# Attention with a mixture of experts on 8 cores: own tokens first, the others in two parts, GpSimd's scaling in halves, new orders

## The chip, the cores and the metric

The kernel runs as one program on the 8 cores of one Trainium2 chip. No core talks to another: each loads its own inputs and stores its own share of the output. The metric is the device time of the slowest core in microseconds (us); lower is better.

## The reference

What is computed, for x of shape (2, 1024, 128):

```
xn = layernorm(x)
s  = attention(xn)          # 16 heads of 8, query i sees keys j <= i, softmax, output projection
g  = silu(moe(xn))          # 8 experts, the 2 best by softmax(xn @ Wr), weights renormalised
# an expert: (relu(xn @ Wg) * (xn @ Wu)) @ Wd, with Wg, Wu (128, 256) and Wd (256, 128)
out = x + s * g
```

All inputs are float32.

## The kernel before

Four cores share a batch of 1024 tokens. Core j of a batch owns every fourth token, 256 in all, and computes queries, experts and output for these; keys and values it computes for all 1024. The tokens come as 8 blocks of 128 (`BLOCKS`); each block begins with 32 of the core's own tokens (`OWN`), so that the own tokens of the turned activations `xn_t` are the first 32 columns of each block of 128.

**Front.** The sync engine (SP) issues all loads in the order written: `x` in two halves, `front` (weights of queries and keys), `more` (weights of values, masks, router), four pieces of the gate and up weights `w_gu`. VectorE takes the statistics of all 8 blocks, ScalarE forms the root by `Ln` and `Exp`, VectorE refines it, and both normalise blocks (`ACT_BLOCKS` are ScalarE's). TensorE, which has run 72 small matmuls on the identity meanwhile, turns the blocks; the turned halves are copied to `xn_t`. Keys of half 0, queries, keys of half 1 and the router's logits follow. Keys and queries are split into three bfloat16 parts each ("high", "mid", "low": `high_k`, `cut`, `mid_k`, `low`, `again`), which DMAs then spread from `terms` into `rows`, the layout in which a head's products are summed.

**Main part.** For each of 4 groups of 4 heads there are five "a" units (scores of queries by keys, in `score_a`; for each, VectorE takes the maximum, named "top"), one split of the maxima in parts (`split_max`), a turn of the maxima (`turn_max`) and their placing in `rows` ("place"), five "b" units (scores of keys by queries with the maximum already subtracted, `score_b`; for each ScalarE takes "exp"), and five "pv" units (`weigh`, probabilities by values). Between them stand 16 "up" steps of the experts (`up`, two float32 matmuls each; ScalarE copies the two results with "relu", GpSimd multiplies them in "hid"), the router's 20 small steps on VectorE (`router`, a generator that is advanced by `next`), the turn of its result (`turn_combine`), four "wide" spreads of it, GpSimd's "scale" of the hidden layer for each expert, and four "down" steps of two experts.

What sets the order is a table of numbers written out by hand. `AT` has a moment for each unit, `LAG` a delay for the step of another engine that follows it, and `schedule()` sorts all of it into one list `ORDER`. Each engine walks this list and issues what is its own, in that order; so each engine's instructions stand in a fixed order and wait for semaphores. In the table before, the router's steps are advanced two before each top (`ROUTES`) and four after each values unit (`VALUE_ROUTES`). The part ahead of `ORDER` is written out in each engine's program. At the end come the last turn of the weighed values, the output projection and the product with g.

Of the kernel before, what the change touches and what calls it, by code (L numbers as in the profile page):

```python
# [20 lines left out]
ALU = mybir.AluOpType  # L21
# [3 lines left out]
P = 128  # L25
CORES = 8
B, S, E = 2, 1024, 128
H, D = 16, 8
# [5 lines left out]
G = 4  # L34
# [16 lines left out]
FRONT = 2 * E + 2  # L51
MORE = 2 * E + 2 * P + EXPERTS
# [8 lines left out]
XN_BANKS = (0, 1, 5, 6)  # L61
# [3 lines left out]
ACT_BLOCKS = (3, 6, 7)  # L65
# [36 lines left out]
def spaced(first, last, count):  # L102
# [5 lines left out]
ROUTES, VALUE_ROUTES = 2, 4  # L108
# [3 lines left out]
    "values": [-21.60, -16.74],  # L112
    "up": [-21.71, -14.39, -13.56, -6.57, -5.16, -4.50, -1.42, 0.42, 2.21, 2.75,
           3.13, 5.70, 6.34, 6.58, 8.14, 9.43],
    "a": [-4.07, -2.08, 1.91, 2.29, 2.33, 3.51, 3.56, 7.00, 8.48, 9.00,
          9.87, 11.86, 12.10, 13.48, 14.39, 15.45, 17.78, 18.23, 19.04, 19.05],
    "turn_max": [5.80, 10.80, 15.85, 21.51],
# [4 lines left out]
    "turn_raw": [27.87, 67.41],  # L122
    "combine": [3.30],
    "wide": [4.43, 7.69, 9.06, 13.61],
    "scale": [5.90, 7.67, 15.76, 17.95, 26.67, 30.27, 32.85, 34.45],
    "down": [9.50, 18.62, 20.68, 23.92],
}

LAG = {"up": ("relu", 0.51, "hid", 3.38), "b": ("exp", 0.27), 
       "turn_max": ("place", 0.41), "turn_raw": ("context", 3.72),   # L130
       "down": ("sum", 0.26), "a": ("top", 0.49)}
GATE_AT = 24.73
# [27 lines left out]
def build(nc, x, front, more, w_gate_up, w_down, end, out):  # L160
    ctx = ExitStack()
    with ctx:
# [11 lines left out]
        own_copy = sb("own_copy", [P, TOK])  # L174
        front_sb = sb("front_sb", [P, FRONT])
        w_q, w_k, b_qk = front_sb[:, 0:E], front_sb[:, E:2 * E], front_sb[:, 2 * E:]
        more_sb = sb("more_sb", [P, MORE])
        w_v, b_v, masks_sb = more_sb[:, 0:E], more_sb[:, E:2 * E], more_sb[:, 2 * E:2 * E + 2 * P]
        w_router_sb = more_sb[:, 2 * E + 2 * P:]
# [56 lines left out]
        x_loaded = [sem(f"x_loaded{i}") for i in range(2)]  # L236
# [17 lines left out]
        var_ready = sem("var_ready")  # L254
        root_ready = sem("root_ready")
        scale_ready = sem("scale_ready")
# [59 lines left out]

        HB = BLOCKS // 2

        own_t = xn_t[:, :].rearrange("p (k s) -> p k s", s=P)[:, :, 0:OWN]

        def unit_used(what):

# [747 lines left out]
```

## Time and profile before

| | |
|---|---|
| median of 3 runs | 72.65 us (72.46 to 72.83) |
| time of the profiled execution | 72.43 us |
| its span, first to last instruction, slowest core (core 7) | 70.6 us |
| spans of the 8 cores | 70.2 to 70.6 us |
| TensorE busy (matmul) | 63.5 us, 90% |
| VectorE, ScalarE, GpSimd busy | 49.1, 40.1, 31.6 us |
| chain that ended last, by engine | TensorE 65%, VectorE 19%, DMA 5%, ScalarE 5% |

The time and the span are of the same execution; the 1.8 us between them lie outside the first and the last instruction. Shares of busy time are averages over the span. The engines are PE (TensorE), DVE (VectorE), ACT (ScalarE), POOL (GpSimd), and SP for the queue of DMAs; L12 is line 12 of the kernel.

### The profile page before, as it was taken

The numbers are of one execution on the slowest core, as the hardware profiler recorded it, in microseconds if no ns is written. First come the engines' busy times: TensorE is split into PE (matmuls) and PEld (weight loads), VectorE is DVE, ScalarE is ACT, GpSimd is POOL, SyncE is SP. The second block draws the span as 40 slices with busy tenths as digits, with TensorE's granted clock in tenths as the row PEclk, the third lists the DMA queues.
The fourth block names the chain that finished last, engine by engine and source line by source line (L and its number), as shares of the span: only waits on it lengthen the run. The fifth ranks groups of instructions, "written<-read, shape, count | busy, mean of one in ns | idle before, by whom it ended". The sixth has DMA issues, their size and how long they took to land.

```text
span 70.6 us, 2498 instructions; the slowest of 8 cores (70.2 to 70.6 us)
## 1 busy us (share of the span) xinstructions
PE 63.5 (90%) x1050; PEld 45.8 (65%) x1050; DVE 49.1 (69%) x139; ACT 40.1 (57%) x79; POOL 31.6 (45%) x45
## 2 busy tenths in 40 slices
PE   0999489998999999999999999999999999999800
PEld 0999365995858556686467666476777677867500
DVE  1057882889939999996494899898999400795440
ACT  5201575963973435768962686974042999693300
POOL 5999603460894740199966995760000000000020
PEclk9999999999999999999999999999999999999999
DMA  0698899308689999998870000000000000000001
GB/s 0 212 216 255 261 318 311 146 1 149 124 156 99 190 221 225 215 241 194 191 184 21 9 0 9 0 0 9 0 0 9 0 0 9 0 9 0 0 27 47
DMA packets 3610, 7.17 MB, mean 101 GB/s; under 512 B 400, under 2 KB 1680, under 8 KB 3600
## 3 DMA queue, kind: packets, MB, share of 16 engines
q1 hardware_dynamic: 3600, 7.02, 40.7%
q8 instruction: 8, 0.13, 0.7%
q14 instruction: 2, 0.02, 0.1%
HBM read 4.27 MB, written 0.13 MB: 62 GB/s over the span
## 4 chain that ended last, share of the span: by engine, by line
PE 65%; DVE 19%; DMA 5%; ACT 5%; issue 2%; ACTq 0%
PE ps L961 13%; PE ps L832 13%; PE ps L866 11%; PE ps L899 8%; PE ps L933 7%; DMA x_sb<-x 5%; DVE mx L721 5%; DVE bn L539 2%; PE ps L905 2%; DVE k_rest L566 2%; DVE terms L572 2%; PE ps L852 2%; PE ps L915 2%; ACT terms L466 2%; PE ps L806 2%
## 5 line engine op out<-in xcount | busy, mean ns | idle before, releaser
L721 DVE TENSOR_REDUCE mx<-ps 128x2 f32<-128x1024 f32 (+1 forms) x20 | 24.0, 1220 | 3.3 <-PE ps L905 2.3
L503 ACT ACTIVATE probs<-ps 128x1024 f32<-128x1024 f32 (+2 forms) x20 | 17.8, 938 | 8.9 <-PE ps L944 8.6
L832 PE MATMUL ps<-xn_t,w_gu 128*128 128x256 f32 x64 | 16.0, 388 | 0.4 <-ACT up_sb L496 0.4
L426 POOL TENSOR_TENSOR hid<-gate,up_sb 128x256 f32<-128x256 f32 x16 | 11.3, 727 | 5.6 <-ACT up_sb L496 5.4
L832 PEld LDWEIGHTS ps<-xn_t,w_gu 128*128 128x128 f32 x64 | 11.4, 190 | 2.8 <-ACT up_sb L496 0.8
L432 POOL TENSOR_TENSOR hid<-hid,wide_combine 128x512 f32<-128x512 f32 x8 | 10.0, 1275 | 5.0 <-ACT wide_combine L487 5.0
L961 PE MATMUL ps<-probs,v_all 128*18 128x256 f32 (+7 forms) x256 | 10.2, 288 | 0.0
L436 POOL TENSOR_TENSOR o_t<-gated,x_bias 128x128 f32<-128x128 f32 x1 | 0.5, 453 | 20.2 <-DVE gated L781 20.2
L495 ACT ACTIVATE gate<-ps 128x256 f32<-128x256 f32 x16 | 6.1, 383 | 5.4 <-PE ps L832 5.3
L789 PE MATMUL ps<-ident_h 128*128 128x128 bf16 x84 | 7.2, 264 | 1.8 <-POOL ident_h L398 1.7
L899 PE MATMUL ps<-rows 64*64 64x512 bf16 (+1 forms) x96 | 8.2, 354 | 0.1
L789 PEld LDWEIGHTS ps<-ident_h 128*128 128x128 bf16 x84 | 6.8, 123 | 2.0 <-POOL ident_h L398 1.7
L866 PE MATMUL ps<-hid,w_d 128*128 128x256 f32 x32 | 7.9, 391 | 0.0
L961 PEld LDWEIGHTS ps<-probs,v_all 128*18 128x18 f32 x256 | 5.4, 97 | 3.4 <-issue 1.0
L933 PE MATMUL ps<-rows 64*64 64x256 bf16 (+7 forms) x256 | 6.8, 226 | 0.0
L866 PEld LDWEIGHTS ps<-hid,w_d 128*128 128x128 f32 x32 | 5.7, 189 | 1.6 <-issue 0.9
L933 PEld LDWEIGHTS ps<-rows 64*64 64x64 bf16 x256 | 4.6, 107 | 2.4 <-issue 1.3
L496 ACT ACTIVATE up_sb<-ps 128x256 f32<-128x256 f32 x16 | 6.1, 384 | 0.0
L899 PEld LDWEIGHTS ps<-rows 64*64 64x64 bf16 x96 | 2.7, 105 | 3.8 <-issue 2.0
L944 PE MATMUL ps<-ident_h,masks_h 64*64 64x64 bf16 x128 | 4.4, 191 | 0.0
L905 PE MATMUL ps<-masks_h,ident_h 64*64 64x256 bf16 x64 | 4.2, 269 | 0.0
L736 DVE TENSOR_TENSOR z_t<-ps,z_t 128x256 f32<-128x256 f32 x3 | 1.3, 419 | 3.7 <-PE ps L866 3.7
(117 smaller groups left out, 75.0 us busy)
## 6 DMA issues: line engine op xcount, KB each, us to landing
w_gu<-w_gate_up SPq DMA_DIRECT2D x4, 512.0 KB, 9.2
rows<-terms SPq DMA_DIRECT2D x6, 320.0 KB, 6.8
w_d<-w_down SPq DMA_DIRECT2D x2, 512.0 KB, 8.5
x_sb<-x SPq DMA_DIRECT2D x2, 256.0 KB, 3.7
rows<-terms SPq DMA_DIRECT2D x4, 128.0 KB, 3.1
more_sb<-more SPq DMA_DIRECT2D x1, 260.0 KB, 6.0
end_sb<-end SPq DMA_DIRECT2D x1, 192.5 KB, 7.2
front_sb<-front SPq DMA_DIRECT2D x1, 129.0 KB, 3.6
```

Of the source, the lines that this page charges most:

```text
L426: nc.gpsimd.tensor_tensor(hid[:, s // FC, s % FC, :], gate[:, s % GATES, :], up_sb[:, s % GATES, :], ALU.mult).then_inc(hid_ready, 1)
L432: nc.gpsimd.tensor_tensor(hid[:, e, :, :], hid[:, e, :, :], wide_combine[:, e, :].unsqueeze(1).to_broadcast([P, FC, TOK]), ALU.mult)\
L495: nc.scalar.activation(gate[:, s % GATES, :], ps[:, UP_BANKS[s], 0:TOK], ACT.Relu)
L496: nc.scalar.activation(up_sb[:, s % GATES, :], ps[:, UP_BANKS[s], TOK:2 * TOK], ACT.Copy)\
L503: nc.scalar.activation(probs[:, n % PROBS, :, 0:B_COLS[u]], ps[:, pair:pair + 2, 0:B_COLS[u]], ACT.Exp, scale=SCALE).then_inc(exp_done, 1)
L721: nc.vector.tensor_reduce(found, scores, X, ALU.max).then_inc(a_used, 1)
L789: nc.tensor.matmul(ps[:, WARM_BANK, 0:P], ident_h[:, :], ident_h[:, :], start=True, stop=True)
L832: last = nc.tensor.matmul(ps[:, UP_BANKS[s], i * TOK:(i + 1) * TOK], w_gu[:, e, i, c * P:(c + 1) * P], own_t, start=True, stop=True)
L866: last = nc.tensor.matmul(turn_bank, w_d[:, e, f, :], hid[:, e, f, :], start=(e == experts[0] and f == 0), stop=(e == experts[-1] and f == ...
L899: last = nc.tensor.matmul(ps[c * HALF:(c + 1) * HALF, PAIR_OF[what] + r, at:at + keys], rows[pair_rows(r), g * G // 2 + c, own], rows[pair ...
L933: nc.tensor.matmul(ps[side * HALF:(side + 1) * HALF, pair + r, at:at + w], of[:, keys:keys + HALF], of[:, S + kb * OWN:], start=(i == 0 an ...
L961: last = nc.tensor.matmul(ps[h * SLOT:h * SLOT + VW, PV_BANK, kb * OWN:TOK], v_all[:, kb, g * G + h, 0:VW], probs[:, n % PROBS, h % 2, at: ...
```

## The change

It has five parts.

- **Loads.** The core's own 256 tokens come as a tensor of their own, `x_own` (128 KB), as blocks 0 and 1; the other 768 come as `x_others` in two pieces of 192 KB, blocks 2 to 4 and 5 to 7. The router's weights move from `more` to `front`, and the first piece of `w_gu` is issued ahead of `more`.
- **Normalising.** Statistics, root and normalising go by these three parts. VectorE's steps of the three are interleaved by hand.
- **Own tokens.** They are turned first and copied to a contiguous tile `own_t`; queries and router logits are projected from it at once, and all "up" steps read it. GpSimd copies it to its places in `xn_t`, and copies the query's high part twice, which ScalarE wrote three times before.
- **Orders.** Turns of the others, keys, values, the parts of keys and queries, masks and all 20 router steps get moments in `AT`. All other moments are new.
- **GpSimd.** The memset of all of `v_all` (4096 elements of each partition) is cut to the places that the values do not fill (1280); each "scale" of 512 columns becomes two of 256.

```diff
-            for i in range(2):
-                sp.dma_start(x_sb[:, i * HB:(i + 1) * HB, :], x[i]).then_inc(x_loaded[i], 16)
+            sp.dma_start(x_sb[:, 0:TILES, :], x_own).then_inc(x_loaded[0], 16)
+            for i in range(1, 3):
+                sp.dma_start(x_sb[:, PARTS_OF_X[i].start:PARTS_OF_X[i].stop, :], x_others[i - 1]).then_inc(x_loaded[i], 16)
             sp.dma_start(front_sb[:, :], front).then_inc(front_loaded, 16)
...
+            load_gate_up(0)
             sp.dma_start(more_sb[:, :], more).then_inc(more_loaded, 16)
...
+            pool.wait_ge(own_ready, 1)
+            nc.gpsimd.tensor_copy(xn_t[:, :].rearrange("p (k s) -> p k s", s=P)[:, :, 0:OWN],
+                                  own_t[:, :].rearrange("p (k u) -> p k u", u=OWN)).then_inc(own_placed, 1)
...
-                    nc.gpsimd.tensor_tensor(hid[:, e, :, :], hid[:, e, :, :],
-                                            wide_combine[:, e, :].unsqueeze(1).to_broadcast([P, FC, TOK]), ALU.mult)\
-                      .then_inc(scaled, 1)
+                    for f in range(FC):
+                        nc.gpsimd.tensor_tensor(hid[:, e, f, :], hid[:, e, f, :], wide_combine[:, e, :], ALU.mult)\
+                          .then_inc(scaled, 1)
...
+            root(0)
+            root(1)
+            normalise(1)
+            root(2)
+            act.wait_ge(own_turned, 1)
+            nc.scalar.activation(own_t[:, :], ps[:, TURN_BANK, 0:TOK], ACT.Copy).then_inc(own_ready, 1)
+            normalise(4)
+            normalise(7)
...
+            refining = [refine(i) for i in range(3)]
+            stats(0)
+            stats(1)
+            stats(2)
+            variance(0, 2)
...
+                elif what[0] == "route":
+                    next(routing, None)
...
+            pe.wait_ge(xn_ready[0], TILES)
+            for t in range(TILES):
+                last = nc.tensor.transpose(ps[:, TURN_BANK, t * P:(t + 1) * P], xn[:, t, :], ident[:, :])
+            last.then_inc(own_turned, 1)
...
+            nc.tensor.matmul(ps[:, Q_BANK, 0:TOK], w_q, own_t[:, :], start=True, stop=True).then_inc(q_done, 1)
...
+            def project_keys(c):
+                pe.wait_ge(own_placed, 1)
+                pe.wait_ge(xnt_ready[c], 2)
+                nc.tensor.matmul(ps[:, K_BANKS[c], :], w_k, xn_t[:, c * CH:(c + 1) * CH], start=True, stop=True).then_inc(k_done, 1)
```

**Place 1: TensorE, from the first turn to the first "a" unit.** Before (`rows` is read by the scores, so the last row is the first "a" unit):

```order
L798 MATMUL ps<-ident,xn 128x128 x8
L806 MATMUL ps<-xn_t,front_sb 128x512
L805 MATMUL ps<-xn_t,front_sb 128x256
L806 MATMUL ps<-xn_t,front_sb 128x512
L811 MATMUL ps<-more_sb,own_copy 128x8 x2
L832 MATMUL ps<-xn_t,w_gu 128x256 x2
L818 MATMUL ps<-more_sb,xn_t 128x128 x8
L832 MATMUL ps<-xn_t,w_gu 128x256 x10
L899 MATMUL ps<-rows 64x512 x4
```

The same place on TensorE in the changed kernel, the turns of the others and their keys with their waits:

```order
L893 MATMUL ps<-own_t,front_sb 128x256 [waits own_ready,front_loaded]
L895 MATMUL ps<-front_sb,own_t 128x8 x2
L902 MATMUL ps<-ident,xn 128x128 [waits xn_ready1]
L902 MATMUL ps<-ident,xn 128x128 x2
L902 MATMUL ps<-ident,xn 128x128 [waits xn_ready2]
L902 MATMUL ps<-ident,xn 128x128 x2
L908 MATMUL ps<-xn_t,front_sb 128x512 [waits xnt_ready0,own_placed]
L919 MATMUL ps<-more_sb,xn_t 128x128 [waits xnt_ready0,own_placed,more_loaded]
L919 MATMUL ps<-more_sb,xn_t 128x128 x3
L908 MATMUL ps<-xn_t,front_sb 128x512 [waits xnt_ready1,own_placed]
L935 MATMUL ps<-own_t,w_gu 128x256 [waits xnt_ready1,gu_loaded0]
```

Queries (L805, now L893) and logits (L811, now L895) moved ahead of both key projections, and the first values block (L919) stands between the two; after these rows come three "up" steps, the second values block and four more "up" steps, seven in all before the first "a" unit where there were six.

**Place 2: VectorE, around the first tops** (L721 before, L813 now: the maximum of an "a" unit). Before:

```order
L609 TENSOR_TENSOR ps<-ps,rs 128x16 [waits route_step]
L612 TENSOR_TENSOR ps<-ps,rank 128x16 [waits route_step]
L615 TENSOR_REDUCE rs<-ps 128x2 [waits route_step]
L721 TENSOR_REDUCE mx<-ps 128x2 [waits a_scored]
L618 TENSOR_TENSOR ps<-ps,rs 128x16 [waits route_step]
L630 TENSOR_TENSOR rt<-ps,rt 128x16 [waits route_step]
L721 TENSOR_REDUCE mx<-ps 128x2 [waits a_scored]
L633 TENSOR_TENSOR ps<-ps,rt 128x16 [waits route_step]
L636 TENSOR_REDUCE rs<-ps 128x2 [waits route_step]
L721 TENSOR_REDUCE mx<-ps 128x2 [waits a_scored]
```

Now, on VectorE, the end of the router and what follows it:

```order
L733 TENSOR_TENSOR ps<-ps,rs 128x16 [waits parts_set,route_step]
L734 TENSOR_TENSOR combine_parts<-ps,rs 128x2x8
L755 TENSOR_TENSOR v_all<-ps,more_sb 128x8x4x8 [waits v_done]
L755 TENSOR_TENSOR v_all<-ps,more_sb 128x8x4x8
L737 TENSOR_TENSOR ps<-ps,combine_parts 128x16 [waits route_step]
L738 TENSOR_TENSOR combine_parts<-ps,combine_parts 128x2x8
L741 TENSOR_TENSOR combine_parts<-ps,combine_parts 128x2x8 [waits route_step]
L813 TENSOR_REDUCE mx<-ps 128x2 [waits a_scored] x3
L813 TENSOR_REDUCE mx<-ps 128x2x2 [waits a_scored]
L813 TENSOR_REDUCE mx<-ps 128x2 [waits a_scored]
```

All router steps now stand ahead of the first top, and the five tops of group 0 follow each other with nothing between.

**Place 3: VectorE, the first statistics** in the changed kernel (before, all 8 `BN_STATS` and then all 8 `BN_AGGR` stood in a row):

```order
L592 BN_STATS bn<-x_sb 128x6 [waits x_loaded0]
L592 BN_STATS bn<-x_sb 128x6
L592 BN_STATS bn<-x_sb 128x6 [waits x_loaded1]
L597 BN_AGGR mv<-bn 128x2 [waits block_stats]
L597 BN_AGGR mv<-bn 128x2
L592 BN_STATS bn<-x_sb 128x6 x2
L592 BN_STATS bn<-x_sb 128x6 [waits x_loaded2]
L597 BN_AGGR mv<-bn 128x2 [waits block_stats]
```

The statistics of block 2, which waits for the second load, stand ahead of the variance of the own blocks 0 and 1.

## Rows read from the trace of the kernel before

**Rows 1.** Busy time by stretch: us, PE, PEld, DVE, ACT, POOL, clock, DMA, GB/s

```profile
20.60:32.20 11.60, 11.51 (x101) 7.49 (x104) 10.32 (x24) 6.31 (x19) 5.99 (x9) 1.00 0.92 193
32.20:64.40 32.20, 32.08 (x808) 21.90 (x800) 23.99 (x44) 21.72 (x31) 12.41 (x13) 1.00 0.14 33
```

**Rows 2.** Chain that ended last: start us, us, what

```profile
0.74 3.56 DMA x_sb<-x
4.33 1.66 DVE bn L539 x8
...
6.01 0.65 DVE mv L542 x8
...
7.26 0.18 DVE stat L545
...
8.94 0.64 PE ps L798 x4
...
10.18 1.11 PE ps L806 x2
...
20.69 0.34 PE ps L899 x4
...
32.34 0.22 PE ps L933 x8
```

**Rows 3.** TensorE in order of time, front: start us, us, what, idle before

```profile
1.67 6.20 PE L789 MATMUL ps<-ident_h 128*128 128x128 bf16 x72 [1.67 <-POOL ident_h L398]
...
11.11 0.59 PE L805 MATMUL ps<-xn_t,front_sb 128*128 128x256 f32 x2
11.54 1.02 PE L806 MATMUL ps<-xn_t,front_sb 128*128 128x512 f32 x2
12.40 0.51 PE L811 MATMUL ps<-more_sb,own_copy 128*128 128x8 f32 x4
12.77 1.11 PE L832 MATMUL ps<-xn_t,w_gu 128*128 128x256 f32 x4
...
17.83 2.86 PE L832 MATMUL ps<-xn_t,w_gu 128*128 128x256 f32 x12 [0.44 <-ACT up_sb L496]
```

**Rows 4.** VectorE and ScalarE in order of time, front

```profile
7.95 1.36 DVE L556 TENSOR_SCALAR xn<-x_sb,mv,stat 128x128 f32<-128x128 f32 x5
...
9.61 0.85 ACT L456 ACTIVATE xn_t<-ps 128x256 f32<-128x256 f32 x2 [0.28 <-PE ps L798]
...
15.13 0.63 ACT L466 ACTIVATE terms<-k_rest 128x512 bf16<-128x512 f32 x1 [0.53 <-DVE k_rest L566]
...
17.02 0.19 ACT L478 ACTIVATE ps<-rt 128x16 f32<-128x16 f32 x1 [1.25 <-DVE rt L600]
```

**Rows 5.** VectorE in order of time, values, router, tops, split of group 0

```profile
16.41 0.29 DVE L578 COPY terms<-terms 128x512 bf16<-128x512 bf16 x1
...
16.90 0.75 DVE L680 TENSOR_TENSOR v_all<-ps,more_sb 128x256 f32<-128x256 f32 x2
...
19.79 0.18 DVE L612 TENSOR_TENSOR ps<-ps,rank 128x16 f32<-128x16 f32 x1
20.00 0.17 DVE L615 TENSOR_REDUCE rs<-ps 128x2 f32<-128x16 f32 x1
21.19 1.23 DVE L721 TENSOR_REDUCE mx<-ps 128x2 f32<-128x1024 f32 x1 [1.01 <-PE ps L905]
...
28.30 0.17 DVE L694 TENSOR_REDUCE m_terms<-mx 128x8 f32<-128x16 f32 x1
...
29.08 2.35 DVE L721 TENSOR_REDUCE mx<-ps 128x2 f32<-128x1024 f32 x2
31.34 0.41 DVE L742 TENSOR_TENSOR rows<-rows,ps 128x512 bf16<-128x512 bf16 x1
```

**Rows 6.** What reads or writes w_gu: time from issue to landing

```profile
DMA to landing us min/median/max: 7.3/9.2/10.5
```

**Rows 7.** GpSimd's costliest groups, of the page

```profile
L432 POOL TENSOR_TENSOR hid<-hid,wide_combine 128x512 f32<-128x512 f32 x8 | 10.0, 1275 | 5.0 <-ACT wide_combine L487 5.0
```

More of the change, by code:

```diff
@@ L157, with build @@
 assert TURN_USES[0] == ("combine", 0)
-def build(nc, x, front, more, w_gate_up, w_down, end, out):
+def build(nc, x_own, x_others, front, more, w_gate_up, w_down, end, out):
     ctx = ExitStack()
@@ L338, in values_of, with part_of, others_of, turned_of @@
             return v_all[:, :, :, :].rearrange("p k (j s) w -> p (k j) s w", s=G)[:, f::2, :, :]
+        def part_of(k):
+            return next(i for i, part in enumerate(PARTS_OF_X) if k in part)
+        def others_of(i, first, end):
+            places = xn_t[:, i * CH:(i + 1) * CH].rearrange("p (k b u) -> p b k u", k=BLOCKS // 2, u=OWN)
+            return places[:, 1 + first:1 + end, :, :]
+        def turned_of(i, first, end):
+            return ps[:, XN_BANKS[i][first // 2], first % 2 * P:first % 2 * P + (end - first) * P]
         def pair_rows(r):
@@ L366, in _ @@
             sp.wait_ge(terms_set, 1)
+            sp.wait_ge(q_low, 1)
+            sp.wait_ge(q_copied, 1)
+            for pair in range(G // 2):
+                spread(pair, slice(S, S + TOK), q_loaded)
             sp.wait_ge(k_low, 1)
@@ L371, in _ @@
                 spread(pair, slice(0, CH), k0_loaded)
-            sp.wait_ge(q_low, 1)
-            for pair in range(G // 2):
-                spread(pair, slice(S, S + TOK), q_loaded)
             sp.wait_ge(k_low, 2)
@@ L554, in _, with stats @@
[L554 to L560 removed]
+            def stats(k):
+                if k in (part.start for part in PARTS_OF_X):
+                    dve.wait_ge(x_loaded[part_of(k)], 16)
+                nc.vector.bn_stats(bn[:, k, :], x_sb[:, k, :]).then_inc(block_stats, 1)
@@ L562, in cut @@
+            stats(6)
+            next(refining[0])
+            stats(7)
+            next(refining[0])
+            next(refining[0])
+            normalise(0)
+            next(refining[1])
+            variance(2, 8)
+            next(refining[1])
+            next(refining[1])
+            next(refining[1])
+            normalise(2)
+            normalise(3)
+            for _ in refining[2]:
+                pass
+            normalise(5)
+            normalise(6)
             def cut(c):
@@ L996, in _ @@
                         turn_last(what)
+                elif what[0] == "turn":
+                    turn_block(what[1])
+                elif what[0] == "keys":
+                    project_keys(what[1])
                 elif what[0] == "values":
```

277 lines of the change are left out of this document (155 added, 122 removed), and 8 rows, old and new, of the table AT.

## The prediction

> **What bounds the kernel now.** I read the busy time by stretch first. From 20.6 us to 64.4 us TensorE is busy 43.59 of 43.80 us [rows 1]; no other engine comes near that, though VectorE has 10.32 of 11.60 us in the first of the two stretches. The chain that ended last says the same for the later part, and shows what stands ahead of it: load of x, statistics, root, normalising, turns, keys, then the first "a" unit at 20.69 and the first "b" unit at 32.34 [rows 2]. TensorE's rows in order of time show that even the front is nearly full: from the keys at 10.18 to the first "a" unit the one wait with a name is 0.44 us ahead of 17.83, for ScalarE's copy of an "up" result [rows 3]. So TensorE's work is the same before and after, and the change can win only in two ways: TensorE's continuous work starts earlier, or fewer waits stand in it. The later part has hardly any waits to remove.
>
> **Start of the continuous work.** The first load landed at 4.30 us (0.74 + 3.56) [rows 2] with 256 KB. The own tokens are 128 KB and will land somewhat sooner, but the third statistics (block 2, second load) now stand ahead of the own variance, so what counts is the second load. With it 320 KB are in, 64 KB more than the 256 KB of the row; both halves, 512 KB, were in before the fifth statistics, about 5.15 (4.33 and four of eight in 1.66). My estimate for the second load is 4.55, with bounds 4.3 and 5.15.
>
> The Trainium skill ("DMA: Bandwidth & Descriptors", Anatomy of one DMA) puts a DMA at about 2.0 us fixed plus its bytes by 436 GB/s, fitted on the GpSimd path; by it the 256 KB would have taken 2.6 us, and the row shows 3.56. By that rule the second load would be in at about 3.6 and the sum below would win another 0.5 us or more; the row decides.
>
> From 4.55 VectorE has six statistics (1.66 by 8 each, 0.21), eight variances (0.65 by 8, 0.08) [rows 2], twelve small refining steps and five blocks to normalise (1.36 by 5, 0.27) [rows 4]. A small step that waits for the one before it takes 0.21 (19.79 to 20.00) [rows 5]; where another instruction stands between, about 0.1. The sum is 1.26 + 0.64 + 1.8 + 1.36 = 5.1, and 5.7 if each step takes 0.21. The last block is ready at 9.65 (9.65 to 10.25). Before, it was ready at about 9.3 (7.95 + 1.36) [rows 4]: the split costs VectorE more steps, and all blocks together are later, not earlier.
>
> The own blocks are ready about 7.25: third statistics and two variances 0.37, root 0.60 (6.01 + 0.65 to 7.26) [rows 2], then beside statistics and variances of the others about 1.2 for four refining steps and 0.3 for the block, with 0.2 of waits. TensorE's 72 warm matmuls end at 7.87 (1.67 + 6.20) [rows 3], so the turn starts there; four passes take 0.32 (0.64 for eight) [rows 2], ScalarE's copy to `own_t` 0.42 (0.85 for two) [rows 4], handing over 0.14, queries 0.43 (11.11 to 11.54), logits 0.37 (12.40 to 12.77) [rows 3]: TensorE is at 9.65. The turns of the others are 0.48 each, by the same 0.08 a pass: 10.6. Keys follow at 10.75. Before they stood at 10.18 [rows 2]. The keys are 0.57 later, but queries and logits are behind us.
>
> **To the first "a" unit.** Before, keys to "a" took 20.69 - 10.18 = 10.51 us [rows 2]. Out of this go queries 0.43 and logits 0.37. Out goes also the wait of 0.44 [rows 3]: ScalarE's first relu stood behind the router's exp, which waited 1.25 us for VectorE [rows 4]; now it stands ahead of it. ScalarE's last part of the keys ended at 15.76 [rows 4]; it moves by the keys' 0.57 and less, because the query's copy writes 256 columns where it wrote 768, so the first relu pair is done by about 16.7 and TensorE needs it at 17.1. In comes a seventh "up" step, 0.95 (2.86 by 3) [rows 3]. So 10.51 - 0.43 - 0.37 - 0.44 + 0.95 = 10.22, and the first "a" unit stands at 20.97. Like for like, before it would have stood at 20.69 + 0.95 = 21.64. **Gain here: 0.67 us.**
>
> `more` is needed at 11.65, for the values between the keys, and is now issued behind 512 KB of `w_gu`. The nearest row is the fastest load of `w_gu`, 7.3 us [rows 6], which was issued fifth, near 2.6 if I take 0.45 for each issue from 0.74 on, and so landed at 9.9 with the same bytes ahead of it. It is hidden by 1.7 us. The keys' parts reach `rows` about 0.5 later than before; the last part's copy ended at 16.70 [rows 5], the next consumer stands at 20.97, and queries, whose spread was issued behind the keys', now go first. GpSimd's copy to `xn_t` and the shorter memset lie between 5 and 9.3, ahead of the keys: nothing.
>
> **What is given back before the first "b" unit.** VectorE ends the keys' parts at about 17.2 (16.70 + 0.5) and has the router's 18 remaining steps (0.21 each, 3.8) and the second pair of values adds (0.7) [rows 5]: first top at 21.8, where it was 21.19 after an idle 1.01 [rows 5]. Tops then follow each other at 1.14 (2.35 for two, less the overlap) [rows 5]. TensorE issues "a" 0 at 20.97, two "up" steps, "a" 1 at 23.3, "a" 2 at 23.7. Top 0 ends at 23.0, so "a" 2 need not wait; top 1 starts at 23.65 because "a" 1 comes late, and from there VectorE sets the pace: top 1 to 24.8, top 2 to 25.9, top 3 to 27.1, top 4 to 28.3. "a" 4 waits for top 2: TensorE is there at 25.6 and stands 0.35. "a" 6 waits for top 4 and stands about 0.15. That is 0.5, against 0.25 of such waits before. Two banks of scores are the reason. The split (0.78 from 28.30) and the placing (0.41) [rows 5] lie behind "up" steps. So of 0.67 some 0.25 is given back: the first "b" unit at 31.9 instead of 32.34. **0.42 to 0.45 us left.**
>
> **From there to the end.** 32.20 us with 0.12 us not busy [rows 1]. The orders of this part differ in few places (a down step later by one unit, a "b" unit ahead of an "a" unit). There is nothing to win and 0 to 0.4 to lose; I take 0. The scales in halves: one of 512 columns takes 1.275 us [rows 7]; two of 256 can't be less in sum, and if each carries 0.1 more the eight cost GpSimd 1.6 us. GpSimd is busy 12.41 of the last 32.20 us and 5.99 of the 11.60 before them [rows 1], which leaves room. Nothing on the path. If that cover went, each us would be one of TensorE.
>
> **Sum.** The profiled execution has 72.43 us with a span of 70.6. Less 0.45: 71.98, a span of 70.15. The median of the runs shown, 72.65, lies 0.22 above that execution; so I forecast 72.2 us. 0.5% is 0.36 us, about what a measurement of this kernel can tell from no change; faster by that means below 72.29.
>
> **The rivals.**
> - **The start is eaten up: no change.** The bounds above, added: last block at 10.25 instead of 9.65 moves the second turn by about 0.1; a second load at 5.15 instead of 4.55 moves all by 0.6. Then the first "a" unit stands at 21.5 or later, the gain is about nothing, the time 72.65. For it: the third statistics ahead of the own variance, and three landings where two were. Against: the rate that the first load shows.
> - **Slower: the router's block delays the tops.** Now that all router steps stand ahead of the first top, nothing else fills VectorE when one of them waits. From the first top, seven tops, the split and the placing take 9.3 us (7 by 1.14, 0.78, 0.41, handing over), so the first "b" unit stands at the first top plus 9.4, if that is later than TensorE's 31.9. It decides from a first top at 22.5 on, and the kernel is slower by 0.5% from 23.3 on: 1.5 us later than I reckon. A router exp late by two relu pairs and steps at 0.28 would do it; first top 23.8, "b" at 33.2, time 73.5. Against: ScalarE is free from about 16.7.
> - **Faster by more: nothing is given back.** The loads in small pieces land early (second at 4.0), the tables' new order leaves no wait at the tops, and the small waits between formats on TensorE shrink: 0.67 + 0.4, time 71.6. For it: VectorE's busy share around the tops falls by the router steps. Against: with two pairs of banks a top of 1.14 behind an "a" unit of 0.4 must hold TensorE unless "up" steps stand between.
>
> **How the numbers follow.** The likeliest, 72.2 with its own range 71.9 to 72.5, gets 0.50; no gain at all 0.18; slower by one mechanism or another 0.17; faster by more 0.15. The likeliest has about two thirds below 72.29. So faster 0.48, within 0.5% 0.35, slower 0.17. The range, with 1 in 10 left out on each side: 71.6 to 73.0.
>
> **What would show it.** Keys on TensorE at 10.7 (right) or beyond 11.2; the first "a" unit at 21.0 with seven "up" steps ahead of it; no wait for ScalarE's copy near 17; first top near 21.8; "a" 4 released by a top; first "b" unit at 31.9; from there 32.1 us to the last weighed values, TensorE busy all but 0.1 to 0.5 of it. What would make it wrong: `more` later than 11.65, so that values hold the second keys; a wait on tops or exps in the later part, where I take none; a TensorE clock below 1.00 in the front, which these rows show nowhere.

## The result

The changed kernel takes 72.19 us (median, 71.96 to 72.37), the kernel before 72.65 in the same runs: ratio 0.9926, 95% interval 0.9901 to 0.9951. Two of its 12 runs were disturbed (79 us) and are left out. The forecast was 72.2. The number came out; the way to it did not. By the first "b" unit and at the last weighed values nothing is left of the start's gain, and what was measured comes, by the marks below, from the last half microsecond of the program, of which the prediction says nothing.

The profiled execution took 72.00 us (72.43 before). Cores and their spans, of the changed kernel:

```profile
core 0: 70.0 us, clock 1.000
core 1: 70.2 us, clock 0.995
...
core 5: 69.6 us, clock 1.000
core 6: 69.7 us, clock 1.000
```

The chain that ended last, of the changed kernel (core 1, the slowest), as [rows 2]:

```profile
1.65 4.65 DMA x_sb<-x_others
6.33 0.29 DVE bn L592
...
8.72 0.39 ACT own_t L500
9.25 0.67 PE ps L893 x2
...
11.27 1.10 PE ps L908 x2
...
21.11 0.34 PE ps L1002 x4
...
23.87 3.02 DVE mx L813 x3
```

The third load leads it; before it was the first. VectorE's three maxima at 23.87 are new in it. Busy by stretch, of the changed kernel, as [rows 1]:

```profile
20.60:32.20 11.60, 11.18 (x98) 6.92 (x100) 11.02 (x25) 5.97 (x19) 7.32 (x11) 1.00 0.91 201
32.20:64.40 32.20, 31.95 (x809) 22.01 (x802) 23.98 (x44) 21.92 (x32) 11.93 (x18) 1.00 0.17 36
```

TensorE now has gaps of 0.42 us around the first tops (0.09 before), and VectorE is busy 11.02 of 11.60 us (10.32 before). Marks on TensorE and VectorE, read off the rows in order of time of each of the 8 cores, medians in us (the slowest core of each execution in brackets: core 7 before, core 1 after):

```
                                  before            changed           differs
first keys                         9.85 (10.18)     10.98 (11.27)     +1.1
first "a" unit                    20.31 (20.62)     20.75 (21.04)     +0.4
first top                         20.88 (21.19)     22.28 (22.58)     +1.4
first "b" unit                    31.86 (32.17)     31.90 (32.19)      0.0
last weighed values end           64.03 (64.34)     64.01 (64.30)      0.0
last instruction of VectorE ends  67.63 (67.95)     67.62 (67.90)      0.0
end of span                       70.31 (70.64)     69.98 (70.22)     -0.3 to -0.4
```

**The end.** Behind the output's store each engine reports and waits for the others. The records, as the trace has them: GpSimd's last two stand 0.43 to 0.44 us apart on all 8 cores before, and 0.08 on all 8 after. SyncE's waits show the same. Before, core 7:

```profile
SPq L162 <- PEq L162: 0.5, 1, 0.5
```

Changed, core 1:

```profile
SPq L171 <- PEq L171: 0.2, 1, 0.2
```

One transfer goes with it. DMA queues between 70 and 71 us of core 1 before:

```profile
q14 instruction: 1, 0.01, 3.0%
```

It is an 8 KB packet of a queue that the profile calls "instruction": the code of an engine, and of GpSimd, as the experiments make likely. It begins at 70.85 us, 0.7 us behind GpSimd's last record (70.15), so GpSimd did not wait in those 0.43 us for the bytes of this packet; the two only go together. In the changed kernel the packets of this queue stand at 16.5, 32.4 and 39.0 us on core 1, and none at the end. Records of GpSimd, its waits and semaphores included: 65 before, 75 after.

### The profile page after: what moved, and what is told of

It is laid out like the page before. It is cut to its first block, busy times and chain, and to the rows that moved or that the text cites. A ratio compares the mean times of both kernels' runs of the same rounds, so it can differ in the third digit from the quotient of the medians.

```text
span 70.2 us, 2525 instructions; the slowest of 8 cores (69.6 to 70.2 us)
## 1 busy us (share of the span) xinstructions
PE 62.9 (90%) x1050; PEld 45.5 (65%) x1050; DVE 50.6 (72%) x147; ACT 41.1 (59%) x84; POOL 31.3 (45%) x56
## 4 chain that ended last, share of the span: by engine, by line
PE 68%; DVE 16%; DMA 7%; issue 2%; ACT 2%; SPq 1%; ACTq 0%
PE ps L935 18%; PE ps L1064 11%; DVE mx L813 11%; PE ps L969 11%; PE ps L1036 7%; DMA x_sb<-x_others 7%; PE ps L1002 5%; PE ps L908 3%; PE ps L919 3%; PE ps L1018 2%; PE ps L1008 1%; PE ps L1047 1%; DVE bn L592 1%; PE ps L893 1%; PE ps L955 1%
## 5 line engine op out<-in xcount | busy, mean ns | idle before, releaser
L813 DVE TENSOR_REDUCE mx<-ps 128x2 f32<-128x1024 f32 (+1 forms) x20 | 23.6, 1219 | 2.4 <-PE ps L1008 1.2
L935 PE MATMUL ps<-own_t,w_gu 128*128 128x256 f32 x64 | 15.7, 386 | 0.0
L935 PEld LDWEIGHTS ps<-own_t,w_gu 128*128 128x128 f32 x64 | 11.5, 190 | 2.5 <-issue 0.8
L468 POOL TENSOR_TENSOR hid<-hid,wide_combine 128x256 f32<-128x256 f32 x16 | 11.2, 728 | 2.6 <-ACT wide_combine L540 2.6
L881 PE MATMUL ps<-ident_h 128*128 128x128 bf16 x84 | 6.6, 250 | 1.8 <-POOL ident_h L429 1.7
L881 PEld LDWEIGHTS ps<-ident_h 128*128 128x128 bf16 x84 | 6.2, 114 | 2.0 <-POOL ident_h L429 1.7
L592 DVE BATCH_NORM_STATS2 bn<-x_sb 128x6 f32<-128x128 f32 x8 | 2.1, 284 | 3.8 <-DMA x_sb<-x_own 2.4
```

Of the source, the lines that this page charges most:

```text
L468: nc.gpsimd.tensor_tensor(hid[:, e, f, :], hid[:, e, f, :], wide_combine[:, e, :], ALU.mult)\
L813: nc.vector.tensor_reduce(found, scores, X, ALU.max).then_inc(a_used, 1)
L881: nc.tensor.matmul(ps[:, WARM_BANK, 0:P], ident_h[:, :], ident_h[:, :], start=True, stop=True)
L935: last = nc.tensor.matmul(ps[:, UP_BANKS[s], i * TOK:(i + 1) * TOK], w_gu[:, e, i, c * P:(c + 1) * P], own_t[:, :], start=True, stop=True)
```

## Experiments

Twelve kernels. A ratio is the time by that of the kernel before, with its 95% interval; marks (keys, first "a", first "b") are of one profiled execution of each kernel. The first question was the end, since all of the gain stands there.

**1. Ten idle instructions more on GpSimd, in the kernel before.**

```diff
+            for k in range(10):
+                nc.gpsimd.memset(spare[:, k:k + 1], 0.0)
```

> The kernel before, with ten one-column memsets of an unused tile added to GpSimd where it is idle (ahead of its copy of the own tokens). Theory 1 (the gain lies in the last two instructions of GpSimd's end barrier, which stand 0.435 us apart in every core before and 0.083 us in every core after, and the number of GpSimd's instructions decides that): the gap falls to about 0.08 us, the time by 0.35 us, to 72.3 us, ratio 0.995. Theory 2 (the gain comes from the new front and orders): gap 0.435 and time 72.65 as before, within 0.1 us.

Measured: 72.22 us, ratio 0.995 (0.9922 to 0.9977). GpSimd's last two records stand 0.08 apart on all cores, the 8 KB packet came at 38.5 us, everything up to the last half microsecond is as before. Theory 1 holds: a kernel gets faster by 0.4 us from ten instructions that do nothing, and it is then as fast as the changed kernel (72.22 and 72.19).

**2. One idle instruction more,** in the kernel before.

```diff
+            for k in range(1):
+                nc.gpsimd.memset(spare[:, k:k + 1], 0.0)
```

> The kernel before with one such memset on GpSimd instead of ten. Theory 1: if the gap sits exactly on a border between two instructions, one more already moves it elsewhere: gap 0.08, 72.3 us; if it is a zone of several instructions, the gap stays near 0.435. Theory 2: 72.65 us either way.

Measured: 73.55 us, slower: 1.0094 (1.006 to 1.0127). Theory 1 had the gap and not the time, theory 2 neither. The gap at the end is gone here too (0.09), but the packet now falls at 68.6 to 69.0 us, among the stores of the output. SyncE's waits on core 2, where it fared worst:

```profile
SPq L162 <- DMA out<-o_t: 3.3, 1, 3.3
```

before, core 2 too:

```profile
SPq L162 <- DMA out<-o_t: 1.3, 1, 1.3
```

The packet took 2.1 us there and the store that shared the time with it landed 2 us late; on the other cores the stores were in about 0.35 us late. So a kernel with the packet behind GpSimd's last instructions is 0.35 us longer than one with the packet at 39 us, and one with the packet beside the stores is 0.9% above the kernel before.

**3. The changed kernel with whole scalings** (67 records of GpSimd).

```diff
-                    for f in range(FC):
-                        nc.gpsimd.tensor_tensor(hid[:, e, f, :], hid[:, e, f, :], wide_combine[:, e, :], ALU.mult)\
+                    nc.gpsimd.tensor_tensor(hid[:, e, :, :], hid[:, e, :, :],
+                                            wide_combine[:, e, :].unsqueeze(1).to_broadcast([P, FC, TOK]), ALU.mult)\
```

> The changed kernel with GpSimd's eight scales as one operation of 512 columns each again, everything else as changed. The prediction's price of the halves is nothing: time within 0.1 us of the changed kernel (72.19), as long as the end gap stays 0.08; if the number of GpSimd's instructions (8 fewer) brings the gap back, 0.35 us more. Rival: the halves let GpSimd and VectorE share better, or the first half comes sooner: 0.2 to 0.5 us slower without them with the gap unchanged.

Measured: 72.12 us, 0.9916 (0.9886 to 0.9946). The halves are worth nothing that these intervals can tell, as forecast; the third packet came at 45 us, gap 0.08. The halves of the changed kernel, from its page:

```profile
L468 POOL TENSOR_TENSOR hid<-hid,wide_combine 128x256 f32<-128x256 f32 x16 | 11.2, 728 | 2.6 <-ACT wide_combine L540 2.6
```

That is 1.2 us more on GpSimd than before [rows 7], where the forecast allowed 1.6, and all of it is hidden.

**4. The packet put back at the end of the changed kernel.** Whole scalings and

```diff
-            nc.gpsimd.memset(values_of(0)[:, :, :, D:VW], 0.0)
-            nc.gpsimd.memset(values_of(1)[:, :, :, 0:D], 0.0)
-            nc.gpsimd.memset(values_of(1)[:, :, :, 2 * D:VW], 0.0).then_inc(values_set, 1)
+            nc.gpsimd.memset(v_all[:, :, :, :], 0.0).then_inc(values_set, 1)
```

> The changed kernel with whole instead of half scalings and one memset of all of v_all instead of three of its parts, so that GpSimd has 65 instructions in the trace, as in the kernel before, and not 75; the longer memset lies in 2.9 us in which GpSimd waits. Theory 1 (the .35 us at the very end is the fetch of a piece of GpSimd's code that falls on its last instructions): the last 8 KB fetch moves to the end again, the last two records stand about .43 us apart instead of .08, and the median is 72.5 us (ratio .997 to .999), .35 above the kernel with whole scalings alone. Theory 2 (the gap at the end comes from something else that the change took away, its queues or its end): apart .08, 72.15 us (.992). If the fetch falls a little earlier, beside the stores of the output, up to 73.4.

Measured: 72.62 us, 0.9996 (0.9971 to 1.002). 65 records again, the packet at 71.0 to 71.7, gap 0.41 to 0.43, and the whole gain of the change is gone. SyncE, core 2:

```profile
SPq L171 <- PEq L171: 0.5, 1, 0.5
```

Theory 1 holds for the gap. The time is 0.50 above experiment 3, though, and the gap is 0.33 of it. Part of the rest is the other thing that the edit does: the long memset is back. Core 6, GpSimd and VectorE:

```profile
4.41 3.51 POOL L441 MEMSET v_all<- 128x4096 f32 x1
6.71 1.30 DVE L619 TENSOR_SCALAR xn<-x_sb,mv,stat 128x128 f32<-128x128 f32 x1
```

The changed kernel, core 6:

```profile
6.89 0.34 DVE L621 TENSOR_SCALAR xn<-x_sb,mv,stat 128x128 f32<-128x128 f32 x1
```

VectorE's normalising of the own block, 0.34 us elsewhere, ended at 8.00 to 8.02 on all 8 cores, however early it had begun (6.64 to 7.59), just behind the end of the memset at 7.92. The turn of the own blocks then stood at 8.15 on five cores, and the keys at 11.15 for 10.98 (median of the cores). The five kernels of this study with the long memset all have such an end: on none of their 40 cores was a first block ready on VectorE before 8.00. So this run alone overstates the end a little. The clean pair is the kernel before and experiment 1.

With 1 and 2 this shows from both sides that the measured gain comes from the number of GpSimd's instructions; that it is where a piece of its code ends is the reading that fits the packets. By count of records the packet stood at 71 with 65 (three kernels), at 69 with 66, at 45 with 67, and at 38 to 40 with 75 or 77 (all others), in the old and the new kernel alike. That fits a packet that comes when GpSimd reaches a certain instruction, as between 45 and 68 us GpSimd has none.

The Trainium skill ("Runtime: NRT & Kernel Launch", Instruction fetch mechanics) says that an engine's sequencer fetches its code in blocks through a DMA queue of its own while it executes, and that this is mostly hidden by the pace at which instructions are issued. The queue and its packets are in these traces. Nothing is lost with the packet at 39 us; with the packet at 69 and 71 time is lost. What GpSimd does in the 0.43 us, when the packet has not yet begun, no row shows.

**5. The old order with the new front.** `AT` from the second "up" on, the delays, and the router dealt out between the tops as before; front as changed. Of the table:

```diff
-    "up": [-20.08, -13.98, -12.51, -5.59, -5.27, -5.26, -3.79, -3.60, -3.24, 0.17,
+    "up": [-21.71, -14.39, -13.56, -6.57, -5.16, -4.50, -1.42, 0.42, 2.21, 2.75,
...
-    "a": [-3.64, -2.85, -0.29, 1.47, 2.01, 2.90, 3.18, 6.83, 8.48, 8.76,
+    "a": [-4.07, -2.08, 1.91, 2.29, 2.33, 3.51, 3.56, 7.00, 8.48, 9.00,
```

> The changed kernel's front (own blocks first, three loads, queries and logits before keys, all its engine code, the halves too) with the table of before for everything from the second up step on, and the router's steps dealt out between the tops as before: the front alone. Theory 1 (the new order of what follows the keys gives the start back: .22 us from a lone first a, .21 us at a4 and .11 us at a6, all because the last eleven router steps and the second values stand before the first top): keys stay at 10.97 us, the first a comes 8.8 us later, at 19.8, the first top about 20.7 to 21.0, the first b 11.55 us after the first a at 31.35 instead of 31.9, and the profiled span is about 69.4; median 71.6 us (ratio about .986). Theory 2 (VectorE has worked without a gap since 13 us, so what it does before the maxima are placed is the bound and the order is indifferent): maxima placed at 31.3 as before, first b at 31.8 to 31.9, 72.2 us (.993).

Measured: 73.18 us, 1.0068 (1.0042 to 1.0095). Both theories missed. One half of theory 1 came out: from first "a" to first "b" it is 11.55 us as before. But TensorE came late to the first "a" (10.38 us behind the keys, with six "up" steps ahead of it; 9.77 in the changed kernel, with seven). TensorE in order of time, core 1:

```profile
19.22 2.86 PE L935 MATMUL ps<-own_t,w_gu 128*128 128x256 f32 x12 [1.26 <-ACT up_sb L549]
```

ScalarE, same core:

```profile
18.41 0.19 ACT L533 ACTIVATE ps<-rt 128x16 f32<-128x16 f32 x1 [1.25 <-DVE rt L690]
18.53 0.37 ACT L548 ACTIVATE gate<-ps 128x256 f32<-128x256 f32 x1
```

That is the wait that the forecast took out at 0.44 us [rows 3, 4]: with ScalarE's first relu behind the router's exp, the new front would have paid 1.26. The new order is not a cost that could be left off; it pays for the front.

**6. The new order with the old front.** The table from the first "up" on, in the kernel before; router ahead of the tops. The table's lines are those of 5 with the signs changed, and

```diff
-ROUTES, VALUE_ROUTES = 2, 4
+ROUTES, VALUE_ROUTES = 0, 9
```

> The kernel before with its own front and with the changed kernel's table from the first up on: one more up before the first a, the second values and all router steps ahead of the first top. Theory 1 (the new order gives .55 us back): keys at 9.85 us as before, first a .95 us later at 21.3, first top after the router at about 22, first b at 32.4 instead of 31.9, span 70.8, median 73.2 (ratio 1.007); the last two records of GpSimd stand .43 us apart as before. Theory 2 (order indifferent): 72.65 (1.000).

Measured: 73.20 us, 1.0089 (1.0056 to 1.0123); slower. Keys to first "a" 11.31, first "a" to first "b" 11.15 us, gap at the end 0.42. Theory 1 holds: the two fronts give the same 11.15 us with this order and the same 11.55 with the old, so the order alone sets it. The new order has one "up" step less in that stretch (0.93, by 2.79 us for three before), so 10.62 would be equal; 0.53 is given back.

**7. The third load from ScalarE's queue.** In the changed kernel the third piece of x is issued third by SyncE. Here ScalarE issues it, ahead of its table load.

```diff
-            for i in range(1, 3):
+            for i in range(1, 2):
...
+            act.dma_start(x_sb[:, PARTS_OF_X[2].start:PARTS_OF_X[2].stop, :], x_others[1]).then_inc(x_loaded[2], 16)
```

> The changed kernel with the third load of x issued from ScalarE's queue at the very start instead of third from the sync engine. Theory A (the late third load, 5.3 to 6.3 us, holds VectorE's chain for the others and with it the keys and the router steps): it lands about 0.9 us sooner, the last block, the keys and the first top move up by 0.4 to 0.8 us and the time falls by about as much, to 71.6 us. Theory B (the tops set the pace, and they are held by TensorE's order, not by VectorE's start): first top earlier, first b unit unchanged, time within 0.15 us of 72.19.

Measured: 72.19 us, 0.9924 (0.9893 to 0.9955); median over the cores: keys 10.70 for 10.98, first "b" 31.63 for 31.90. The third load was in by 4.5 us on every core, so theory A had the load right, but the time is that of theory B, and not for B's reason: the slowest core (core 4) had its keys at 11.20 because of the warming. Core 4:

```profile
1.67 6.72 PE L882 MATMUL ps<-ident_h 128*128 128x128 bf16 x72 [1.67 <-POOL ident_h L429]
8.22 0.39 PE L890 MATMUL ps<-ident,xn 128*128 128x128 f32 x2
```

Its own blocks were normalised at 6.8 to 7.0 us. On core 7 of the same execution the 72 ended a us sooner:

```profile
1.67 5.72 PE L882 MATMUL ps<-ident_h 128*128 128x128 bf16 x72 [1.67 <-POOL ident_h L429]
```

TensorE between 5 and 7 us on core 4 (us, busy and matmuls, clock, DMA share, GB/s):

```profile
5.00:7.00 2.00, 2.00 (x22) 1.00 0.67 214
```

and core 7:

```profile
5.00:7.00 2.00, 2.00 (x39) 1.00 0.73 216
```

22 matmuls in 2 us against 39, 91 and 51 ns each. From 2.5 to 5 us both run at 96 ns; the change to the quicker pace comes at another moment on each core, and the granted clock reads 1.00 in both.

**8. and 9. Sixty warming matmuls instead of 72,** with experiment 7's load and alone.

```diff
-WARMING = 72
+WARMING = 60
```

> The changed kernel with its third load of x issued from ScalarE's queue, and 60 instead of 72 warming matmuls. Theory 1 (with the third load in time, the end of the warming holds the own blocks' turn on the slowest core, 8.22 us where their blocks were ready at 7.0): the turn starts near 7.6 us on the slowest core and near 7.1 on the rest, the keys come at 10.6 on the slowest (11.20 with 72) and the spread over the cores shrinks; first b at most at 31.6, median 71.75 us (ratio .988). Theory 2 (the matmuls run at their slow pace of about 96 ns until a moment that doesn't depend on their count, and with fewer of them the turns and queries run at that pace): keys at 10.9 or later on the slowest core, 72.1 us (.992). Theory 3 (the slow pace lasts longer and the keys too run in it): slower than 72.65.

> The changed kernel with 60 instead of 72 warming matmuls and nothing else: its third load stays third on SyncE's queue. Theory 1 (two things hold the front by turns, the late loads on some cores and the warming's end on others, and the slowest core has one or the other): alone it gains little, keys at 11.1 or later on the slowest core (11.27 with 72, 10.76 with both edits), median 72.0 us (ratio .991). Theory 2 (the warming alone held the slowest core): as with both, 71.55 us (.985).

Measured: with the load 71.54 us, 0.9845 (0.9804 to 0.9885), keys at 10.76 on the slowest core, first "b" 31.68; alone 71.98 us, 0.9862 (0.981 to 0.9913), keys at 11.36 on the slowest core. Theory 1 of each is borne out by the marks of the profiled execution, within 0.2 us; the intervals of 8 and 9 overlap, and the time of 9 is lower than its marks would make it. Either edit alone leaves the slowest core's keys where they were (11.27, 11.20, 11.36), and with both they stand 0.5 us sooner. Each of these is one execution: in experiments 10 to 12, which have both edits, the slowest core's keys stand at 10.82, 11.01 and 11.26. The median over the cores is steadier: 10.98 changed, 10.70 and 11.07 with one edit, 10.50 to 10.72 with both. That two edits together are worth more than the sum of each is likely, by the medians of the times (72.19; 72.19 and 71.98; 71.54), and not shown beyond their intervals.

**10. One copy from VectorE to GpSimd,** on top of 8 (as 11 and 12).

```diff
-                nc.vector.tensor_copy(k_terms[:, 4, at], k_terms[:, 1, at]).then_inc(k_again, 1)
+                if c == 0:
+                    nc.vector.tensor_copy(k_terms[:, 4, at], k_terms[:, 1, at]).then_inc(k_again, 1)
...
+            nc.gpsimd.tensor_copy(k_terms[:, 4, CH:2 * CH], k_terms[:, 1, CH:2 * CH]).then_inc(k_again, 1)
```

> The kernel with the third load from ScalarE's queue and 60 warming matmuls, and in it one copy of 128x512 halfwords (the second again, 0.82 us on VectorE) done by GpSimd ahead of its first product. Theory 1 (from the keys to the placed maxima VectorE works without a gap, 18.5 us of work, and that is what sets the first top, the wait at a4 and the first b): the first top comes 0.7 us sooner after the keys (11.3 us after them before this edit, 10.6 now), a4's wait of 0.3 us goes, and the first b falls from 20.92 us after the keys to about 20.5; median 71.15 us (ratio .979). Theory 2 (TensorE's own order sets the first b, its switches between products and scores): 20.85 to 20.92 us after the keys, 71.5 us (.9845). Theory 3 (the copy holds up GpSimd's products, so the up steps' buffers): slower than 71.5.

Measured: 71.59 us, 0.983 (0.9787 to 0.9874): nothing against 8, as theory 2 said. The first top came 0.74 us sooner (10.57 behind the keys for 11.31), and the first "b" not at all (20.92). VectorE, core 0:

```profile
21.12 1.22 DVE L818 TENSOR_REDUCE mx<-ps 128x2 f32<-128x1024 f32 x1
23.16 4.62 DVE L818 TENSOR_REDUCE mx<-ps 128x2 f32<-128x1024 f32 x4 [0.82 <-PE ps L1007]
```

TensorE, core 0:

```profile
22.70 0.63 PE L1007 MATMUL ps<-rows 64*64 64x512 bf16 x8
...
25.57 0.41 PE L1007 MATMUL ps<-rows 64*64 64x512 bf16 x4 [0.41 <-DVE mx L818]
```

The second top waits for the second "a", which stands behind two "up" steps (22.70), and "a" 4 waits as before. VectorE's queue is not the only bound.

**11. The order around the tops as before,** on top of 8.

```diff
-              -20.57, -18.97, -18.92, -18.32, -18.14, -16.85, -15.82, -13.92, -7.91, -6.45],
+              -20.57, -18.97, -18.92, -18.32, -3.27, -3.26, -0.50, -0.49, 1.50, 1.51],
...
-    "a": [-3.64, -2.85,
+    "a": [-3.64, -3.62,
...
-    "combine": [0.48],
-    "wide": [2.39,
+    "combine": [2.50],
+    "wide": [3.00,
```

> The kernel with the third load from ScalarE's queue and 60 warming matmuls, and in it the order around the first maxima as in the kernel before: the second a directly behind the first, the last six router steps between the first tops and not ahead of them, the second values ahead of the first top, the turn of the combine weights behind a4. Theory 1 (the router's block ahead of the first top gives the start back): first top 1.0 us sooner, no wait at a4, first b 20.4 to 20.5 us after the keys and not 20.92; median 71.1 us (ratio .979). Theory 2 (VectorE's work up to the placed maxima is the same sum in either order, so only TensorE's one switch less counts): first top sooner, third top where it was, first b 20.8 to 20.9 us after the keys, 71.5 us (.984). Theory 3 (the combine weights come later and hold the scalings): slower than 71.6, with the loss after the first b.

Measured: 71.53 us, 0.9821 (0.9779 to 0.9862): nothing against 8, theory 2 again. No wait at "a" 4, yet the first "b" again 20.92 behind the keys. With the combine weights later, TensorE's switches between "a", "up" and "wide" cost 0.1 to 0.15 each where I had put them. That two orders and one unloaded VectorE give the same 20.92 I can't explain by one cause; for 10 it is the chain just shown, for 11 I take it for a sum of small things, which is not shown.

**12. Second "a" directly behind the first,** VectorE's second values five router steps sooner, on top of 10.

```diff
-              -20.57, -18.97, -18.92, -18.32, -18.14, -16.85, -15.82, -13.92, -7.91, -6.45],
+              -20.57, -18.97, -18.92, -18.32, -11.68, -11.67, -11.66, -11.65, -7.91, -6.45],
...
-    "a": [-3.64, -2.85,
+    "a": [-3.64, -3.62,
```

> The kernel with the third load from ScalarE's queue, 60 warming matmuls and the second again on GpSimd, and in it one move more: the second a stands directly behind the first, as in the kernel before, and not behind two up steps; for this VectorE adds the second values five router steps sooner. Nothing else of the order is touched. Theory 1 (two bounds lie on each other after the first a: the late first top, and the late second a, each of which lets the third top end and a4 start at the same moment; taking away one alone, as with again on GpSimd, moved nothing, 20.92 us from the keys to the first b): with both gone, the second top starts about 0.8 us sooner after the keys, a4 doesn't wait (0.41 us), the lone first a's switch (0.11 us and more) goes, and the first b comes 20.4 to 20.6 us after the keys; median 71.2 us (ratio about .979). Theory 2 (the first b is held by a third thing, the up steps that wait for ScalarE's and GpSimd's buffers, as 20.92 us in three different orders suggest): 20.9 us, 71.55 us (.983).

Measured: 71.29 us, 0.9795 (0.977 to 0.9819), keys to first "b" 20.61: theory 1. Taking the copy away alone (10) moved nothing, with the second "a" moved as well the first "b" came sooner. The second "a" was never moved alone; 11 moved it together with router steps and combine weights. Core 0:

```profile
20.63 0.39 PE L1007 MATMUL ps<-rows 64*64 64x512 bf16 x4
...
24.84 0.39 PE L1007 MATMUL ps<-rows 64*64 64x512 bf16 x4
...
27.48 0.41 PE L1007 MATMUL ps<-rows 64*64 64x512 bf16 x4 [0.50 <-DVE mx L818]
```

"a" 4 at 24.84 has no wait; the next one (0.50) has appeared at "a" 6, so 0.31 us are won where 0.32 to 0.52 were expected. This is the fastest kernel of the study: 2.05% below the kernel before, the changed one 0.74%.

## Why the prediction was right in its number and wrong in its way

That the number came out is luck: the 0.45 us that it was built on were not there at the first "b" unit, and 0.35 us from another place took their stead. By its own steps, on the slowest core of the changed kernel (core 1):

- **Second load 4.55:** third statistics at 4.58. Right (3.72 to 4.64 over the cores). The 3.6 worked out from the Trainium skill's rule ("DMA: Bandwidth & Descriptors", Anatomy of one DMA) is near the earliest core, 0.9 us too early for this one.
- **Own blocks ready 7.25, turn at 7.87 behind the warming: here it failed.** VectorE, front:

```profile
4.58 0.29 DVE L592 BATCH_NORM_STATS2 bn<-x_sb 128x6 f32<-128x128 f32 x1 [0.44 <-DMA x_sb<-x_others]
...
6.33 0.29 DVE L592 BATCH_NORM_STATS2 bn<-x_sb 128x6 f32<-128x128 f32 x1 [0.94 <-DMA x_sb<-x_others]
6.54 0.30 DVE L597 BATCH_NORM_AGGREGATE mv<-bn 128x2 f32<-128x6 f32 x3
6.75 0.13 DVE L604 SCALAR_TENSOR_TENSOR stat<-mv,stat 128x2 f32<-128x2 f32 x1
```

  and TensorE there:

```profile
1.67 5.61 PE L881 MATMUL ps<-ident_h 128*128 128x128 bf16 x72 [1.67 <-POOL ident_h L429]
8.27 0.41 PE L889 MATMUL ps<-ident,xn 128*128 128x128 f32 x2 [1.00 <-ACT xn L492]
```

  Block 5 belongs to the third load, and its statistics stand ahead of the first refining step of the own blocks. That load landed at 6.30 (1.65 + 4.65; 5.3 to 6.3 over the cores), where I took all 512 KB to be in by 5.15 as before. The root of the own blocks was ready at 5.6 and lay 1.1 us. I priced the second load's place in VectorE's queue and not the third's. On six of the other cores the warming held the turn (7.7 to 8.2); that part I had. The shorter memset, which the prediction put at nothing, is a second term missed in this step: with the long one the own block could not have been ready before 8.01 (experiment 4). It took off 0.2 us from the keys of the median core and next to nothing here: with the third load so late, VectorE's own block was ready at 7.86 anyway, and the turn waited for ScalarE's at 8.13.
- **Turn to TensorE free, 1.78** (its terms make 1.68)**:** 8.27 to 10.12 is 1.85. Others' turns 1.10: 1.15. Right; keys at 11.27 for 10.75, beyond the 11.2 named as the mark of a miss.
- **Keys to first "a" 10.22:** 9.77. The wait of 0.44 is gone, as said; the seventh "up" was priced at 0.95, and steps without a stop between take 0.86 to 0.90 (3.60 us for four), all seven of them. The remaining 0.07 is a reading: 20.69 and 32.34 are the chain's entries for the first "a" and "b", TensorE's own rows have 20.62 and 32.17. TensorE, core 1, as [rows 3]:

```profile
11.27 1.10 PE L908 MATMUL ps<-xn_t,front_sb 128*128 128x512 f32 x2 [0.17 <-ACT xn_t L518]
...
13.96 2.75 PE L935 MATMUL ps<-own_t,w_gu 128*128 128x256 f32 x12
...
17.44 3.67 PE L935 MATMUL ps<-own_t,w_gu 128*128 128x256 f32 x16
```

  First "a" at 21.04 for 20.97: two misses of 0.5 that cancel.
- **`more` hidden by 1.7:** landed at 10.4, needed at 11.34 by the masks and at 12.20 by the values. Right here; on core 4 it landed at 11.39, with 0.7 us to spare.
- **First top 21.8:** 22.58. The late keys are 0.5 of it and one copy is 0.53, and the router's steps and the values after it took 4.3 us where 4.6 were reckoned. The copy, in the changed kernel:

```profile
17.47 0.82 DVE L668 COPY terms<-terms 128x512 bf16<-128x512 bf16 x1
```

  against 0.29 at 16.41 [rows 5]. GpSimd's first product now begins 0.06 us ahead of it:

```profile
17.41 2.15 POOL L461 TENSOR_TENSOR hid<-gate,up_sb 128x256 f32<-128x256 f32 x3 [1.05 <-ACT up_sb L549]
```

  where before it came 1.2 us after its end. In experiments 5 and 6, with GpSimd free at that moment, the copy took 0.29. Here it ended at 18.29, 0.15 us behind the first of the three products (17.41 to 18.14), as if it had waited for that one, like the normalising for the memset in experiment 4. The Trainium skill ("GPSIMD Engine Reference", Specifications) has GpSimd share its SBUF interfaces with VectorE, with contention for VectorE's instructions in a 2-port perf mode or with two SBUF inputs. The copy has one input, so the 0.53 us fit this only if it runs in such a mode, which no row shows.
- **Given back 0.25, from "a" 4 (0.35) and "a" 6 (0.15): here it failed again.** It was 0.53, by experiment 6. "a" 4 waited 0.29:

```profile
26.28 0.41 PE L1002 MATMUL ps<-rows 64*64 64x512 bf16 x4 [0.29 <-DVE mx L813]
```

  The waits were sized about rightly (TensorE idle 0.42 us in this stretch). But the prediction set 0.25 us of such waits before against them, and [rows 1] leave 0.09 in all. Missing too is that the lone first "a" costs a second switch between scores and "up" steps: "a" 0 to 2 take TensorE 0.45 and 0.77 us, where 0.66 and 0.34 were enough. First "b" forecast at 31.9 on the slowest core, found at 32.19 (32.17 before). So the rival "the start is eaten up", which had 0.18, is what happened up to there: "a" like for like gained 0.5, and it was gone by the "b".
- **The rest 32.1 us and free of new waits:** 32.10 from first "b" to last weighed values, TensorE busy all but 0.25. Right.
- **Sum -0.45:** of it -0.02 to -0.05 at the last weighed values, -0.35 at GpSimd's last instructions. The term that made the number isn't in the sum. Without it the forecast would have been 0.35 to 0.4 us too low and the kernel no faster than before: with the end as in the changed kernel, the kernel before takes 72.22 us (experiment 1).

## What to carry to other kernels

A kernel's time can hang on how many instructions an engine has, whatever they do, and so probably on where its code is cut into pieces: before a gain of half a per cent is credited to an edit, look at whether the number of instructions of some engine has changed, at the code queue's packets, and at the last two records of each engine; a few idle instructions settle it. A load that is split has as many landing times as parts, and each wait for one holds everything behind it in its engine's queue: price every one. When an edit that removes a wait moves nothing, look for the second wait that ends at the same moment; here the first "b" moved only when two had gone (experiments 10 and 12), and likely so in the front (7, 8 and 9). A long memset on an idle engine is not free when another engine's work can't end beside it (experiment 4).

## What the runs showed of the hardware

- With 65 records of GpSimd its last two stand 0.41 to 0.44 us apart and an 8 KB packet of the "instruction" queue follows 0.7 to 1.0 us behind them, which costs 0.35 us; with 66 the packet falls beside the output's stores (one took 2.1 us) and the kernel is 0.9% slower; with 67 or more it comes at 38 to 45 us and no time is lost that the marks show.
- The three loads of x (128, 192 and 192 KB) landed at 2.9 to 3.7, 3.7 to 4.6 and 5.3 to 6.3 us over the cores, where two of 256 KB were both in by 4.2 to 4.95. With the third issued from ScalarE's queue all three were in by 5.6 on every core of experiments 7, 8 and 10 to 12, but the first came only at 3.5 to 4.6.
- A VectorE copy of 128x512 halfwords took 0.82 us beside a GpSimd product and 0.29 without, and 0.29 too where it began together with a GpSimd copy; the same copy on GpSimd, beside a VectorE subtraction, took 1.18, where another GpSimd copy of this size took 0.61 (11.94 us, core 1 of the changed kernel).
- VectorE's normalising of one block (128x128 float32, 0.34 us) ended at 8.00 us or later wherever GpSimd's memset of 4096 elements ran until 7.92, and took up to 1.37 us for it.
- The 72 warming matmuls of the changed kernel took 5.6 to 6.7 us, by core, as the change from about 96 to about 53 ns each came early or late.
